# Two layer-2 weight loads made to wait for the six copies of x0

### What is the reference?

```python
def _L0_rec_ref(input, W0, b0, W1, b1, W2, b2):
    x_vec = input                                    # [B, 64, 16]
    outs = []
    for W, b in params:                              # three layers, 128 maps each
        z = jnp.einsum('bhd,bfd->bhfd', x_vec, input)
        B, h, f, d = z.shape
        z = z.reshape(B, h * f, d)
        x_vec = jnp.einsum('oc,bcd->bod', W, z) + b[None, :, None]
        outs.append(x_vec.sum(axis=2))
    return jnp.concatenate(outs, axis=1)
...
z = _L0_rec_ref(e, ...)
h = jnp.concatenate([z, dense_ctx], axis=1)
h = jnp.maximum(h @ W_top1 + b_top1, 0.0)
h = jnp.maximum(h @ W_top2 + b_top2, 0.0)
y = h @ W_top3
```

### Which lines change?

SyncE, which had waited only for the gather of block 0, waits also until all six banks of x0 have been copied, and then issues the two loads of layer-2 weights and everything behind them.

```diff
             sp.wait_ge(gathered[0], 16 * LOOKUPS[0])
+            sp.wait_ge(x0_copied, len(X0_BANKS))
             sp.dma_start(parts_raw, ins["w1_parts"]).then_inc(parts_in, 16)
             sp.dma_start(w1[:, W1_EARLY:, :], ins["w1_whole"][:, W1_EARLY:, :]).then_inc(w1_in, 16)
             spread_x1(0, X1_SELECTED, X1_SELECTED + 2)
```

### What did one profiled run look like?

The page is one execution under the profiler, slowest core; times in us unless marked ns, Lnnn a source line. Parts: engine busy times, 40 slices in busy tenths (PEclk is TensorE's granted clock), DMA queues, the critical chain, the costliest instruction groups (busy, mean ns, idle before and its releaser), DMA issues.

```text
span 217.1 us, 2510 instructions; the slowest of 8 cores (185.8 to 217.1 us)
## 1 busy us (share of the span) xinstructions
PE 173.6 (80%) x1033; PEld 129.8 (60%) x1033; DVE 139.8 (64%) x133; ACT 53.5 (25%) x78; POOL 30.6 (14%) x36
## 2 busy tenths in 40 slices
PE   0066111139979999999699999999999999999996
PEld 0065110028858886447565655657656899988985
DVE  1061000006869969985699999999999999943100
ACT  3200000007500130003126353320132437721210
POOL 4787878500000000000000000000000000000000
PEclk9999555555999999999999999999999999999985
DMA  5978910000036994002888963600076400000000
GB/s 97 310 243 288 286 13 8 6 0 0 3 50 150 231 230 117 0 0 29 157 181 279 335 204 101 191 0 0 3 143 146 153 0 3 0 3 0 3 3 0
DMA packets 8466, 21.53 MB, mean 99 GB/s; under 512 B 1398, under 2 KB 4855, under 8 KB 7048
## 3 DMA queue, kind: packets, MB, share of 16 engines
q1 hardware_dynamic: 7432, 21.12, 36.1%
q0 software_dynamic: 1024, 0.26, 1.4%
HBM read 17.05 MB, written 0.39 MB: 80 GB/s over the span
## 4 chain that ended last, share of the span: by engine, by line
PE 55%; issue 21%; DVE 15%; DMA 7%; ACT 1%; SPq 1%; DVEq 0%
PE l_ps L613 30%; DVE low L449 7%; DVE prod L410 7%; DMA w<-in_w_second 5%; PE l_ps L671 4%; PE l_ps L620 3%; PE g_ps L715 3%; PE l_ps L621 3%; PE l_ps L628 3%; PE l_ps L715 2%; DMA x1h<-x 2%; PE g_ps L699 2%; PE t_ps L727 2%; PE l_ps L687 2%; PE g_ps L660 1%
## 5 line engine op out<-in xcount | busy, mean ns | idle before, releaser
L613 PE MATMUL l_ps<-prod,w 128*128 128x256 f32 (+1 forms) x342 | 102.9, 449 | 3.1 <-DVE prod L410 3.0
L613 PEld LDWEIGHTS l_ps<-prod,w 128*128 128x128 f32 x342 | 63.5, 191 | 29.3 <-issue 20.4
L410 DVE TENSOR_TENSOR prod<-x1h,x0f 128x2048 f32<-128x2048 f32 x30 | 68.4, 2284 | 4.7 <-DMA x1h<-x 3.7
L500 ACT ACTIVATE high<-prod 128x1024 fp32r<-128x1024 f32 (+2 forms) x28 | 28.1, 1003 | 81.0 <-DVE prod L410 48.8
L410 DVE TENSOR_TENSOR prod<-x0h,x0f 128x512 f32<-128x512 f32 (+2 forms) x30 | 19.7, 720 | 36.3 <-ACT x0f L556 34.0
L449 DVE TENSOR_TENSOR low<-prod,high 128x1024 fp32r<-128x1024 f32 (+2 forms) x28 | 32.2, 1151 | 3.2 <-ACT high L500 3.1
L280 POOL DMA_INDIRECT emb<-in_table,table_rows x32 | 30.4, 951 | 10.9 <-issue 8.4
L620 PE MATMUL l_ps<-high,w_high 128*128 128x256 f32 (+1 forms) x75 | 31.1, 434 | 0.0
L715 PE MATMUL g_ps<-emb,x1h 128*128 128x128 f32 x24 | 5.5, 311 | 22.3 <-issue 22.3
L621 PE MATMUL l_ps<-high,w_low 128*128 128x256 f32 (+1 forms) x75 | 23.0, 327 | 0.0
L620 PEld LDWEIGHTS l_ps<-high,w_high 128*128 128x128 f32 x75 | 14.1, 188 | 5.7 <-ACT high L500 3.7
(11 more groups left out here) (53 smaller groups left out, 79.9 us busy)
## 6 DMA issues: line engine op xcount, KB each, us to landing
w<-in_w SPq DMA_DIRECT2D x4, 1024.0 KB, 11.3
w<-in_w_whole SPq DMA_DIRECT2D x2, 1088.0 KB
x0f<-x0f_dram SPq DMA_DIRECT2D x2, 1024.0 KB, 12.9
x1h<-x SPq DMA_DIRECT2D x8, 256.0 KB, 5.6
w<-in_w_parts SPq DMA_DIRECT2D x1, 1920.0 KB
x1h<-x SPq DMA_DIRECT2D x14, 128.0 KB, 3.2
w<-in_w_first SPq DMA_DIRECT2D x1, 1152.0 KB
w<-in_w_second SPq DMA_DIRECT2D x1, 1024.0 KB
```

Source lines behind the costliest of these rows:

```text
L410: return nc.vector.tensor_tensor(to(rows, first, count), left.unsqueeze(1).to_broadcast([right.shape[0], count, cols]), right, ALU.mult)
L500: nc.scalar.activation(high[:, g.split % 2, 0:n * g.cols], prod[:, g.buf, tile_cols(g, len(g.whole), n)], ACT.Copy).then_inc(high_ready, 1)
L613: mm = nc.tensor.matmul(sums_to(g), whole_weights(g, t), prod[:, g.buf, tile_cols(g, n, 1)], start=g.first and n == 0, stop=g.last and not ...
```

### How fast was the old version?

| what | value |
|---|---|
| time, median of 3 runs | 218.87 us (218.62 to 219.2) |
| the profiled execution: its own time | 219.02 us |
| span of its slowest core, core 5 | 217.1 us |
| median span of die 0 / of die 1 | 189.0 us / 216.1 us |
| span and mean granted TensorE clock of core 0 | 189.7 us, 0.987 |
| span and mean granted TensorE clock of core 5 | 217.1 us, 0.914 |
| core 5: PE, DVE, ACT, POOL busy | 173.6, 139.8, 53.5, 30.6 us |

### What happened to the run time?

Change in run time: +12.5%.

The changed kernel takes 248.34 us (median of 4 runs, 246.15 to 250.48), the kernel before 218.75 us (4 runs). The ratio is 1.1255, with a 95% interval of 1.1223 to 1.1287: slower by 12.6%. The ratio rests on the executions that count as fast, for the changed kernel those of 246.15 and 246.41 us, and so is not the ratio of the two medians.

A forecast was written before the change was run, and what follows sets the result against it. Die 1, crawling while x0 is spread, was taken to set the end. Without the crawl: span 189.0 + 7.0 us, plus 1.9 us to measured time and about 1 us to the slowest core, 199 us; range 195 to 226.

The forecast's parts named there:

- The crawl was to vanish: Spreading of x0 on die 1: likeliest case, die 1 no longer crawls and has die 0's median span, 189.0 us against 216.1.
- 7 us were to be paid for the later weights: Ahead of layer 2, on a core that does not crawl: w1_parts issued 6.9 us later, x1 moves by 7.0 us, nothing hides it.
- The step that failed first: Spreading of x0 on die 1: the crawl hangs on the two weight loads, as it begins within some 5 us of them.
- 27 us were booked as a gain: Span of die 1 against die 0: about 27 us hang on one disturbance, which moving the loads would take away.
- The rival: Spreading of x0: TensorE's own start on the four cores sets off the crawl, so it stays; 225 us, slower given 0.40.
- The fallback: Whole kernel if the crawl stays: die 1 loses its 27 us as before and pays nearly 7 us on top, 225 us.

### Why was the prediction wrong?

The forecast was 199 us, from 219. While x0 is spread, the four cores of one die crawl: TensorE takes a product only every 2 to 3 us, for some 25 us. The crawl was to vanish, and 7 us were to be paid for the later weights. The changed kernel took 248.34 us.

**The step that failed first: that the two weight loads start the crawl.** In the changed kernel TensorE crawls from about 21 us on, works 0.27 us in the stretch from 22 to 24 us, and the DMA is 0.11 busy there; the loads are issued at 51 us, 30 us later. So 27 us were booked as a gain that the change does not bring. In the kernel before the crawl merely began 3 to 5 us behind the loads on every core of the die, and so it did behind TensorE's own start, which lay 3.3 to 4.0 us ahead of the loads. With the eleven products that TensorE does ahead of x0 left out, TensorE started 3.45 us later on one core and its drop in pace came 3.65 us later there, though the loads were issued 0.4 us earlier. The rival, that TensorE's own start sets off the crawl and the change then only costs, had been named, at 40%; that the crawl stays was right, and that one trace speaks for its cause as far as the onset goes. But the crawl is more than TensorE's: with those products left out, TensorE spread all of x0 at full pace on two of the four cores (up to 25.97 us on one), and ScalarE's copies and VectorE's products were held up there all the same, to the same 47 to 50 us as on the others. What holds the engines, and what makes one die crawl and not the other, stays open; on the chip where both kernels' cores were compared it was the same die for both.

**The step that was missing: what the later loads do to the clock of the work behind them.** The fallback was 225 us: the crawl stays, and nearly 7 us are paid. That case exists. In the profiled execution core 1 crawled, paid, kept a granted clock of 1.00 (2.4 GHz) behind it, and ended at 223.6 us. But cores 2 and 3, which share a pair as 0 and 1 do and fall together, went to 0.81, a value between the two levels of 1.2 and 2.4 GHz, at 61 to 62 us, and ended at 241.0 and 244.2 us. Between the slowest cores of the two profiles there are 27.1 us (244.2 less 217.1): 4.4 us until layer 2 begins (65.88 against 61.51 us), and 22.7 us behind that point (178.3 against 155.6), where the same work runs at 0.81 in place of 1.00. Core 1, which made the same restart at 0.50 and then had 1.00, needed 156.8 us for it.

**The main cause, shown:** a lasting fall of the granted clock from 1.00 to 0.81 on cores that have crawled costs some 22 us, and moving the loads onto layer 1 brought it in each of 12 executions, where before it was rare (18 of 24 pairs of crawled cores with the change, against 2 of 44). With 3 MB loaded at the new point and nothing waiting for them, loads and weights otherwise as before, the kernel took 241.57 us in place of 219.0: 22.6 us for the clock alone, since crawled pairs that kept 1.00 in the same executions ended at 214.7 to 217.6 us, as before. In the trace the clock falls at 61 us, with no new pause near it. The change took 246.69 us beside it on the same chip, so 5.1 us are left for the wait for the weights and the slow restart. That is the price that had been put at 7.0 us; on a core that does not crawl it measures 6.8 us, on a crawled one 4.4 us, since there layer 1 itself, begun at a lower clock, took 10.1 us in place of 7.9 and hid more of the load.

**Which part of the change does it.** Either is enough to bring the fall, though not in every pair: core 1 above had the late loads and a pause of 5.7 us and kept 1.00. A pause of 6.5 us between layers 1 and 2, with the loads where they were, took 250.73 us, and every crawled pair went to 0.81. With the pause mostly filled by products of the identity and the loads late, 245 to 247 us came in three of four runs, and 224.71 us in the fourth, in which no crawled pair fell. In the changed kernel the load acts first: in the traces the clock of the crawled cores that fell goes to 0.81 at 57 to 62 us, with the loads running, some microseconds ahead of TensorE's pause or within about 1 us of its beginning (60 to 61 us). With the pause alone it goes there only at 77 to 79 us, behind the restart. With only the 1 MB of the second load late, and so no pause, the crawled cores kept 1.00 and the time was 219.09 us, ratio 1.0017: there the lateness alone cost nothing. Why a load or a pause brings the fall, and why in some pairs only, stays open.

The Trainium skill, in "TensorE: Matmul & The Clock Gate", section "Seeing it yourself", describes a peak-current limiter that "takes the whole die to K/N = 13/16" and keeps it there for as long as the dense products last. 13/16 is 0.8125, and the 0.81 of these traces, which on cores 2 and 3 holds until about 220 us, agrees with the value and with the holding. It does not agree with the whole die: in that execution cores 0 and 1 of the same die ran at 1.00 from 75 us on.

The forecast took the clock of layers 2 and 3 from the kernel before, 1.00 on all four cores of a die, as if it belonged to that work. The same products can run at 1.00 or at 0.81, and a profile of one execution showed only the first.

### What carries over to other kernels?

A stall that begins right behind a load can also begin right behind something else that the load follows: before moving the load, look for a core or a die that does the same without stalling, for what else started a fixed time ahead, and for whether the other engines stand still as well. Late loads are not free where they land: full-rate DMA beside dense TensorE work, or a pause of some microseconds ahead of a long dense stretch, can cost the clock of everything behind them, here 22 us, four times the wait itself. So look at the granted clock of each core behind the place that was changed, in several executions, and not at the waits alone.

### What did the runs show of the hardware that was not expected?

- The granted clock has lasting stretches at 0.81. They begin on the two cores of a pair within 1 us of each other and end only in the last stage (at about 220 us on core 3 of the changed kernel).
- The same kernel, unchanged, had one or two pairs at 0.81 in 9 of 22 executions, 11 of the 13 pairs on the die that does not crawl, where its 208 to 212 us stay hidden behind the 217 us of the other die.
- TensorE, ScalarE and VectorE of all four cores of one die can be held up together from about 20 to 47 us, with the DMA at 0.1 for most of it and no wait in the profile that explains it. TensorE takes one small product every 2 to 3 us, and in the kernel before ScalarE made the first copy 8 to 32 us after its bank was full, while GpSimd went on to issue a gather every 1.2 us. The granted clock falls to 0.50 (1.2 GHz) behind the drop in pace, not ahead of it.
